# Recommendation tower: one semaphore for each group of four gathers, and eight picked tables in the last iteration

### What is the reference?

```python
e = jnp.stack([tbl_f[ids[:, f]] for f in range(26)], axis=1)      # shortened: 26 tables
combined = jnp.concatenate([e, dense_x[:, None, :]], axis=1)
interact = jnp.einsum('bfd,bgd->bfg', combined, combined)
z = interact[:, _TRIU_I, _TRIU_J]                                  # 351 pairs
h = jnp.concatenate([z, dense_x], axis=1)
h = jnp.maximum(h @ W_top1 + b_top1, 0.0)                          # 479 -> 512
h = jnp.maximum(h @ W_top2 + b_top2, 0.0)                          # 512 -> 256
y = h @ W_top3                                                     # 256 -> 1
```

### What does the change do?

Every turn group of a tile gets a semaphore of its own. A gather counts up the one of its group, and TensorE waits, ahead of each group, for the gathers of that group alone. The queue of the loads waits for all five. The late gathers and the sixth turn group are gone; the last iteration picks all eight tables, so it converts the ids of the second four and makes one-hot tiles 2 to 7, and its list is written anew.

```diff
@@ -51,10 +51,6 @@
 NT = len(T_GROUPS)
 NTURNS = TPI * NT
 NGROUPS = NP_ + NTURNS
-
-
-LATE = PICKED[-4:]
-T_GROUPS.append(range(NGA + 1 + NP_ - len(LATE), NGA + 1 + NP_))
 
 
 
@@ -86,14 +82,14 @@
     ("gram", 1, 5), ("layer", 6), ("gram", 1, 6), ("gram", 1, 7), ("pairs", 0),
 ]
 LAST = [
-    ("pick", 0), ("add", 1), ("turn", 0, 0), ("pick", 1), ("pairs", 1), ("onehot", 2), ("turn", 0, 1), ("turn", 0, 2),
-    ("layer", 0), ("turn", 0, 3), ("onehot", 3), ("turn", 0, 4), ("layer", 1), ("pick", 2), ("pick", 3), ("dense", 0),
-    ("turn", 1, 0), ("layer", 2), ("turn", 1, 1), ("turn", 0, 5), ("layer", 3), ("gram", 0, 0), ("gram", 0, 1),
-    ("turn", 1, 2), ("turn", 1, 3), ("gram", 0, 2), ("gram", 0, 3), ("layer", 4), ("gram", 0, 4), ("gram", 0, 5),
-    ("turn", 1, 4), ("turn", 1, 5), ("gram", 0, 6), ("gram", 0, 7), ("layer", 5), ("gram", 1, 0), ("gram", 1, 1),
-    ("layer", 6), ("add", 0), ("gram", 1, 2), ("gram", 1, 3), ("pairs", 0), ("gram", 1, 4), ("gram", 1, 5),
-    ("early", 0), ("gram", 1, 6), ("gram", 1, 7), ("early", 1), ("early", 2), ("early", 3), ("early", 4),
-    ("early", 5), ("early", 6),
+    ("pick", 0), ("ids", 1), ("add", 1), ("turn", 0, 0), ("pick", 1), ("pairs", 1), ("onehot", 2), ("turn", 0, 1),
+    ("turn", 0, 2), ("layer", 0), ("onehot", 3), ("turn", 0, 3), ("turn", 0, 4), ("layer", 1), ("pick", 2), ("onehot", 4),
+    ("pick", 3), ("dense", 0), ("onehot", 5), ("turn", 1, 0), ("layer", 2), ("pick", 4), ("onehot", 6), ("turn", 1, 1), ("pick", 5),
+    ("onehot", 7), ("layer", 3), ("pick", 6), ("pick", 7), ("turn", 1, 2), ("gram", 0, 0), ("gram", 0, 1), ("layer", 4),
+    ("gram", 0, 2), ("turn", 1, 3), ("gram", 0, 3), ("layer", 5), ("gram", 0, 4), ("turn", 1, 4), ("gram", 0, 5),
+    ("layer", 6), ("gram", 0, 6), ("gram", 0, 7), ("gram", 1, 0), ("gram", 1, 1), ("add", 0), ("gram", 1, 2),
+    ("gram", 1, 3), ("pairs", 0), ("gram", 1, 4), ("early", 0), ("gram", 1, 5), ("early", 1), ("gram", 1, 6),
+    ("early", 2), ("gram", 1, 7), ("early", 3), ("early", 4), ("early", 5), ("early", 6),
 ]
 
 GRAM_SHARES = [1, 2, 0, 2, 2, 2, 1, 1, 1, 2, 1, 0, 1, 2, 2, 2]
@@ -124,7 +120,7 @@
     return 1 + max(n for n, g in enumerate(groups) if g[0] == "pick" or g[1] == t)
 
 
-for order in (FIRST, ORDER):
+for order in (FIRST, ORDER, LAST):
     assert len(banked(order)) == NGROUPS and NGROUPS % 2 == 0
 
 
@@ -231,8 +227,7 @@
         s_feat_high = sem("s_feat_high")
         s_feat_low = sem("s_feat_low")
         s_dense = sem("s_dense")
-        s_gathered = [sem(f"s_gathered{t}") for t in range(TPI)]
-        s_late = [sem(f"s_late{t}") for t in range(TPI)]
+        s_gathered = [[sem(f"s_gathered{t}_{g}") for g in range(NT)] for t in range(TPI)]
         s_gathering = sem("s_gathering")
         s_group = sem("s_group")
         s_out = sem("s_out")
@@ -268,6 +263,10 @@
             def load_ids(i, t):
                 sp.dma_start(idx[t][:], ids_t[i * TPI + t]).then_inc(s_ids[t], 16)
 
+            def landed(i, t):
+                for g, slots in enumerate(T_GROUPS):
+                    sp.wait_ge(s_gathered[t][g], i * (16 * len(slots)) + 16 * len(slots))
+
             def load_feat(i):
                 sp.dma_start(feat[:], dense_x[i]).then_inc(s_feat, 16)
 
@@ -308,14 +307,14 @@
 
 
 
-                sp.wait_ge(s_gathered[0], i * (16 * NGA) + 16 * NGA)
+                landed(i, 0)
                 load_ids(i + 1, 0)
                 sp.wait_ge(s_onehot, i * NP_ + HALF)
                 load_pids(i + 1, 0)
                 sp.wait_ge(s_feat_low, i + 1)
                 load_feat(i + 1)
 
-                sp.wait_ge(s_gathered[1], i * (16 * NGA) + 16 * NGA)
+                landed(i, 1)
                 load_ids(i + 1, 1)
                 if first:
                     load_weights()
@@ -356,21 +355,12 @@
                         nc.gpsimd.indirect_dma_start(
                             out=emb[t][:, n, :], out_offset=None, in_=tables[f],
                             in_offset=bass.IndirectOffsetOnAxis(ap=idx[t][:, f:f + 1], axis=0),
-                        ).then_inc(s_gathered[t], 16)
+                        ).then_inc(s_gathered[t][n // 4], 16)
 
             gathers(0, None)
             gathers(1, FIRST)
             with pool.Fori(2, ITERS) as i:
                 gathers(i, ORDER)
-
-            pool.wait_ge(s_group, (ITERS - 1) * NGROUPS + turned(LAST, 0))
-            pool.sem_inc(s_gathering, 1)
-            for t in range(TPI):
-                for n, f in enumerate(LATE):
-                    nc.gpsimd.indirect_dma_start(
-                        out=emb[0][:, t * len(LATE) + n, :], out_offset=None, in_=tables[f],
-                        in_offset=bass.IndirectOffsetOnAxis(ap=idx[t][:, f:f + 1], axis=0),
-                    ).then_inc(s_late[t], 16)
 
         @block.tensor
         def _(pe):
@@ -403,14 +393,11 @@
             def turn(i, order, prev, t, g):
 
                 n = group(order, "turn", t, g)
-                if g == 0:
-                    pe.wait_ge(s_gathered[t], i * (16 * NGA) + 16 * NGA)
-                if g == NT:
-                    pe.wait_ge(s_late[t], 16 * len(LATE))
+                slots = T_GROUPS[g]
+                pe.wait_ge(s_gathered[t][g], i * (16 * len(slots)) + 16 * len(slots))
                 wait_bank(i, n, order, prev)
-                for k, f in enumerate(T_GROUPS[g]):
-                    rows = emb[t][:, f, :] if g < NT else emb[0][:, t * len(LATE) + k, :]
-                    mm = pe.transpose(group_ps[n % 2][:, k * P:(k + 1) * P], rows, ident[:])
+                for k, f in enumerate(slots):
+                    mm = pe.transpose(group_ps[n % 2][:, k * P:(k + 1) * P], emb[t][:, f, :], ident[:])
                 mm.then_inc(s_group, 1)
 
             def gram_step(i, order, prev, t, m):
```

### Where does the old version spend its time?

One profiled execution on the slowest core, in us unless ns is written; L12 is line 12 of the kernel. 1 busy time (PEld: TensorE's weight loads), 2 busy tenths in 40 slices (PEclk: granted clock), 3 DMA queues, 4 the chain that ended last, 5 costly groups with the idle time before them and its releaser, 6 DMA issues.

```text
span 422.3 us, 7676 instructions
## 1 busy us (share of the span) xinstructions
PE 349.9 (83%) x2284; PEld 311.4 (74%) x2284; DVE 309.0 (73%) x997; ACT 275.4 (65%) x590; POOL 293.0 (69%) x303
## 2 busy tenths in 40 slices
PE   0567686897989799898989799889989799838786
PEld 0567576896778797897789788888789777736685
DVE  5577577885899569986998579976998589514860
ACT  2545666656886588668876678569865677506852
POOL 6777777777777777777777777777777777773000
PEclk9958955999999989999999899999999899969999
DMA  7963273233224232333223322313223322211000
GB/s 218 254 149 102 62 210 105 54 111 106 64 52 114 55 103 62 70 99 101 62 57 109 103 63 54 109 52 105 62 66 96 106 63 55 52 51 44 0 2 0
DMA packets 19764, 35.94 MB, mean 85 GB/s; under 512 B 8917, under 2 KB 11485, under 8 KB 19748
## 3 DMA queue, kind: packets, MB, share of 16 engines
q0 software_dynamic: 9472, 19.42, 18.9%
q1 hardware_dynamic: 10276, 16.32, 12.9%
HBM read 35.70 MB, written 0.01 MB: 85 GB/s over the span
## 4 chain that ended last, share of the span: by engine, by line
PE 37%; ACT 17%; POOL 15%; issue 11%; DVE 11%; DMA 8%; SPq 2%; POOLq 0%; DVEq 0%; ACTq 0%
POOL emb L356 14%; PE group_ps L399 12%; PE gram_ps L434 8%; PE mlp_ps L457 8%; ACT grams L539 7%; ACT embT L539 6%; PE group_ps L413 5%; DMA w_sb<-tbl 4%; DMA emb<-tbl,idx 4%; DVE grams L735 3%; DVE grams L726 3%; DVE onehot L690 2%; ACT pids L545 2%; PE mlp_ps L466 1%; SPq L294 1%
## 5 line engine op out<-in xcount | busy, mean ns | idle before, releaser
L356 POOL DMA_INDIRECT emb<-tbl,idx x288 | 283.6, 985 | 88.3 <-issue 86.5
L539 ACT ACTIVATE embT<-group_ps 128x512 fp32r<-128x512 f32 (+1 forms) x142 | 106.8, 789 | 92.0 <-PE group_ps L399 58.2
L539 ACT ACTIVATE grams<-gram_ps 32x216 f32<-32x216 f32 x336 | 114.3, 340 | 24.7 <-DVE grams L735 11.5
L690 DVE TENSOR_SCALAR onehot<-pids 125x256 fp32r<-125x256 f32 x480 | 111.1, 302 | 14.0 <-PE group_ps L399 8.5
L434 PE MATMUL gram_ps<-embT 128*128 128x224 f32 x512 | 91.7, 317 | 12.7 <-ACT grams L539 8.0
L399 PE MATMUL group_ps<-onehot,table_hi 125*128 125x256 f32 x480 | 76.2, 305 | 26.2 <-DVE table_lo L697 12.6
L434 PEld LDWEIGHTS gram_ps<-embT 128*128 128x128 f32 x512 | 74.0, 211 | 28.0 <-ACT grams L539 11.5
L399 PEld LDWEIGHTS group_ps<-onehot,table_hi 125*128 125x128 f32 x480 | 66.3, 204 | 30.5 <-issue 16.5
L707 DVE TENSOR_TENSOR embT<-group_ps,embT 128x512 fp32r<-128x512 f32 (+1 forms) x82 | 50.4, 636 | 50.6 <-ACT embT L539 50.0
L726 DVE COPY grams<-gram_ps 32x216 f32<-32x216 f32 x176 | 67.3, 385 | 17.0 <-PE gram_ps L434 12.7
L413 PE MATMUL group_ps<-ident,emb 128*128 128x128 f32 x296 | 49.6, 299 | 25.9 <-DMA emb<-tbl,idx 19.8
(11 more groups left out here) (31 smaller groups left out, 100.6 us busy)
## 6 DMA issues: line engine op xcount, KB each, us to landing
pids<-picked_ids SPq DMA_DIRECT2D x16, 512.0 KB, 4.0
emb<-tbl,idx POOLq DMA_INDIRECT x296, 2.5
grams<-tbl SPq DMA_DIRECT2D x3, 448.0 KB
w_sb<-tbl SPq DMA_DIRECT2D x3, 448.0 KB
feat<-dense_x SPq DMA_DIRECT2D x8, 128.0 KB, 2.7
zT<-dense_x SPq DMA_DIRECT2D x8, 128.0 KB, 2.3
w_sb<-w_pairs SPq DMA_DIRECT2D x1, 512.0 KB
w_sb<-w SPq DMA_DIRECT2D x1, 512.0 KB
```

What stands on the lines that cost most here:

```text
L356: nc.gpsimd.indirect_dma_start(out=emb[t][:, n, :], out_offset=None, in_=tables[f], in_offset=bass.IndirectOffsetOnAxis(ap=idx[t][:, f:f + ...
L539: return nc.scalar.activation(o, x, ACT.Copy)
L690: last = nc.vector.tensor_scalar(onehot[k % OH_BUFS][0:ROWS, c, :], pidf[0:ROWS, k, :], float(c), None, ALU.is_equal)
```

### What were the times without the change?

| | before |
|---|---|
| median of 3 runs | 425.2 us (424.6 to 426.04) |
| the profiled execution's own time | 424.5 us |
| its span in the profile | 422.3 us |
| TensorE (PE) busy | 349.9 us, 83% |
| VectorE (DVE) busy | 309.0 us, 73% |
| GpSimd (POOL) busy | 293.0 us, 69% |
| ScalarE (ACT) busy | 275.4 us, 65% |
| mean granted clock of TensorE | 0.935 |

### Did it help?

The kernel now needs 1.6% less time.

The changed kernel takes 416.8 us (median of 4 runs, 416.3 to 419.3), against 424.9 us (median of 4, 422.5 to 426.0) for the kernel before. The ratio is 0.984, with a 95% interval of 0.980 to 0.987. The profiled execution took 417.06 us; its span is 415.2 us, where it was 422.3 us.

A forecast was written before the change was run, and what follows sets the result against it. GpSimd's gathers were taken to set the pace of the steady iterations. The last iteration's -1.8 us and most of the 8 us lead gave about -10 us: 415.5 us, range 409.5 to 421.5 us.

The forecast's parts named there:

- GpSimd paces the steady iterations: Steady iterations: GpSimd's 288 gathers with their issue take 370 us; of 88.3 us idle, 86.5 us are issue.
- An iteration stays at 46 us, and TensorE runs ahead by some 8 us at most: Steady iterations: 36 gathers keep each at 46 us; TensorE's lead, some 8 us at most, carries into the last iteration.
- The waits of the last iteration are filled: Last iteration: TensorE's 8.4 us wait until 376.2 us is filled, and about 1.1 us of slow clock goes too.
- The sum for the last iteration is -1.8 us: Last iteration: 9.0 us of added picks, less 1.3 us of turns, 8.4 us of wait, 1.1 us of slow clock.
- What might shrink it or turn it round: TensorE, running ahead, meets ScalarE's evictions; the last iteration's one-hot tiles coincide with its gram evictions; no size given.
- strongest way to the slower side: VectorE and ScalarE hold TensorE, no lead comes, four added picks' 9.0 us outweigh idle time: 427 us; slower 0.07.

### Why the prediction came out, and the step of it that failed

The prediction was 415.5 us, in a range of 409.5 to 421.5 us; 416.8 us were measured. The main cause of the outcome is the lead, the time by which TensorE runs ahead of the gathers. Before, TensorE could start the turns of a tile only when all 18 of its gathers had landed, and GpSimd, which issues gathers without a pause, needs 46.2 us for an iteration's 36 (from the 72nd gather to the 252nd, with the change as without it); the iterations took 46.4 us, and the work of the other engines takes 45.1 us. With a semaphore for each group TensorE starts a tile on its first four gathers and never waits for a later group, so the iterations go at 45.1 us, and the last one begins 7.7 us sooner, at 344.6 us and not at 352.3 us. With the waits for whole tiles put back in the iterations before the last, and all else as changed, the kernel took 422.7 us, 0.998 of the time before (0.995 to 1.000), where the full change has 0.984. Its last iteration began at 350.6 us, so 6 of the 7.7 us are shown to be the lead; the rest is the pace of the gathers, which differs by as much from profile to profile.

That the time came within 1.3 us is luck in part. The terms of the prediction add up to -9.8 us, and the spans of the two profiles differ by 7.1 us (422.3 to 415.2 us). But the forecast was reckoned down from a median of 425.2 us, above the 424.5 us of the profiled execution, and the changed kernel's median lies 0.3 us below its own profiled execution.

**GpSimd paces the steady iterations.** The prediction read this from 88.3 us of idle time of which 86.5 us were issue. It was right: with one gather fewer for each tile the kernel before needed 45.0 us for an iteration in place of 46.4 us, and the changed one still needed 45.0 us. The kernel before became 17 us faster by it (406.5 us), and about half of that is the iterations' pace: in the spans of the profiles, 17.8 us apart, its last iteration began 8.6 us sooner and took 9.2 us less, as the late gathers landed sooner; the changed one stayed at 416.6 us. By its share of busy time GpSimd would not have been named: its 69% stand behind TensorE's 83% and VectorE's 73%, as the 0.3 us between two gathers are not counted as busy. The Trainium skill, in Perfetto Trace Analysis, under Identifying the Most-Contended Engine, says to take the engine of highest occupancy, and calls occupancy a fair measure of how close GpSimd is to roofline; for TensorE it goes by the weight loads, which were busy for 74% of the span. The measurement differs here and decides: 283.6 us busy and 86.5 us of issue make 370 us of the 371 us between the first gather at 3.5 us and the end of the last one before the late gathers at 374.6 us.

**An iteration stays at 46 us, and TensorE runs ahead by some 8 us at most.** The size was right, the reason was not. The prediction took the 46 us as the pace of all and the 8 us as a limit, the work between the first and the last turn of tile 1, reached soon and then kept. The traces show a lead that grows: turn (1, 0) came earlier by 1.7, 3.2, 4.2, 5.4, 6.6 and 8.0 us in iterations 1 to 6. TensorE's iterations are shorter than GpSimd's by 1.1 to 1.3 us, and it is luck that there were just enough of them to gain about the 8 us of the limit. No turn met a gather that had not landed, so the limit was not reached: the last gather of iteration 6 was issued at 326.6 us and landed near 329.1 us, an estimate with the page's 2.5 us from issue to landing, some 2 us before its turn in the group of transposes from 330.95 us on. The limit exists: in the kernel before with the new semaphores alone, its last iteration left as it was, the gathers ran some 3 us late in the profile, and the last turn of tile 1 in iteration 6 waited 1.9 us for its gathers. That more iterations would meet it, and gain nothing beyond it, was not tried. Gathers that ran 1.8 us later in the profile before (the same gather was issued at 328.3 us) are part of the 8.0 us.

**The waits of the last iteration are filled.** Right. The 8.4 us before 376.2 us are gone, and with them a second wait of 1.5 us, for the first late gathers, which the sum did not name. TensorE's busy time in the last iteration rose by 6.6 us (51.56 to 58.19 us), as the prediction's terms add up to: 9.0 us of picks, less 1.3 us of turns, less 1.1 us of slow clock. By parts it is not so exact. The picks took 8.6 us more (8.51 to 17.08 us) and the turns 1.5 us less (6.95 to 5.49 us). The slow layer part behind the wait is gone, but the layer parts of the last tiles of samples, from the transpose of tile 0's grams on, took 1.6 us more in all (8.07 to 9.64 us). Some of that is slow clock: the first eight of their matmuls took 2.03 us (1.39 us before), the fourth eight 1.06 us. So what was saved of slow clock at one place came back in part at another.

**The sum for the last iteration is -1.8 us.** This is the step that failed: it measured +0.6 us (70.0 to 70.6 us), so the term was 2.4 us too good. What was mis-sized is above all the idle time. The waits for gathers were 9.9 us and went, but TensorE's idle time in the last iteration fell only by 6.0 us (70.0 - 51.6 = 18.4 us, to 70.6 - 58.2 = 12.4 us); 3.9 us came back elsewhere. Where they came back is seen by stretches of the last iteration:

| stretch | before | changed |
|---|---|---|
| opening transposes to first gram step | 31.9 us | 29.8 us |
| to the transpose of tile 0's grams | 10.2 us | 11.5 us |
| to the transpose of tile 1's grams | 11.5 us | 14.1 us |
| to the end | 16.3 us | 15.1 us |

Up to the first gram step the kernel gained 2.1 us, about what the sum says. Then it lost 2.7 us. The gram steps have less beside them to fill the waits for their evictions, as turns and layer parts have been moved ahead of them; that this is the cause was not tried by itself. While VectorE transposes tile 0's grams, TensorE waited 1.3 us before and waits 2.4 us now: the last layer part ran there, and now it runs before. TensorE's waits for ScalarE's gram evictions in the last iteration, of the kernel before and of the changed one:

```profile
PE gram_ps L434 <- ACT grams L539: 1.3, 1, 1.3
```

```profile
PE gram_ps L421 <- ACT grams L526: 3.4, 3, 2.4
```

Between the two transposes the mean granted clock was 0.76 in the changed kernel and 0.85 in the one before, behind stretches in which TensorE had been busy for 10.12 of 11.55 us and for 10.18 of 10.20 us. In that stretch TensorE's idle time rose by 0.8 us and its busy time by 1.8 us (9.07 to 10.89 us). How the loss parts between the missing filler, the clock and the order of the layer parts stays open: with the old order put back from the last gram steps of tile 0 on, the distance between the transposes fell to 12.4 us and the way to the end grew to 16.5 us, the last iteration took 70.1 us, 0.5 us less in all, and the clock stayed low, at 0.72.

**What might shrink it or turn it round.** The prediction feared that TensorE, running ahead, would meet ScalarE's evictions, and that the last iteration's one-hot tiles would come too late. The first is seen: ahead of its gram steps TensorE waited 7.7 us in all for ScalarE's evictions of the vectors, where it was 1.6 us before, and 7.0 us of it lie ahead of the last iteration, within the 45.1 us of the iterations. The second is not: in the last iteration it waited for no one-hot tile. The prediction's strongest way to the slower side was that no lead comes about, since VectorE and ScalarE hold TensorE, at 427 us. The lead came about. Where it was taken away, the time was 422.7 us and not 427 us, since the added picks do fit into the time that was spent waiting, and the last iteration took 70.2 us, 0.2 us more than before. The kernel that does lose is another one: the new last iteration with the wait for whole tiles took 435.5 us, because its list puts turn (1, 0) ahead of four picks, which then wait with it for 9.9 us and come on top: its last iteration took 82.1 us.

**The two parts pay only together.** The prediction added lead and last iteration as two terms. The semaphores alone took 1.004 of the time before (1.001 to 1.007): TensorE came to the late gathers earlier and waited 16.8 us for them, in place of 8.4 and 1.5 us. The new last iteration alone, with the wait for whole tiles everywhere, took 435.5 us. Here the lead was worth something only once nothing at the end of the kernel waited for gathers issued behind all others.

### What carries over to other kernels?

Where one engine issues transfers without a pause and another waits for a whole tile of them, the wait hands the slow engine's pace on; waits for parts of the tile let the rest run ahead, by the difference of the two paces in each iteration, so look at how many iterations there are. Then look for the last thing in the kernel that hangs on the slow engine, here eight late gathers, for they took the whole lead back. A count of busy time and of removed waits held here up to the first gram step, and not in the stretches behind it, so ask of every part that is moved which wait it filled. And look at how far profiles of one pace differ: the gathers alone shifted the start of the last iteration by 1.7 us.

Why one semaphore for each group, and not one count for a tile: the Trainium skill, in DMA: Bandwidth & Descriptors, under Why a DMA increments its semaphore by 16 and not by 1, says that transfers in flight which share a semaphore can bring it to a count before the first of them has landed, and that only the full count tells. No run here shows that, as each kernel waits for the full count of its semaphores.

### What did the runs show of the hardware?

An indirect gather of 128 rows takes 0.98 to 1.00 us of GpSimd's time, and another 0.30 us pass before the next one, in every kernel here. It varies by profile: 982 ns on average in the changed kernel, 997 ns in the one with the semaphores alone, 4.3 us over 288 gathers.

In the kernel with the semaphores alone the mean granted clock in a wait of TensorE of 16.8 us was 0.53, near the lower of its two levels, 1.2 GHz, and the layer part of eight matmuls behind it took 3.62 us. In the wait of 9.9 us of the new last iteration without the lead it was 0.66, and the same part took 3.23 us; in the wait of 8.4 us of the kernel before it was 0.78, and the part took 2.96 us. At the full clock it takes 1.89 us. The Trainium skill, in TensorE: Matmul & The Clock Gate, under What's actually happening, says that the throttled state is the default and that activity releases it; the 0.53, 0.66 and 0.78 in these waits agree.
